# Layer 3 of a fused decoder: the filmed attention's first batch is begun inside the last two quads of the self attention

## What was changed

The norm of the first batch, the projections of the context, the first batch's queries and its first two score tiles are computed inside quads 6 and 7 of the self attention; the first two searches stand around its last DVE steps. The second batch's norm and queries stand between the later work of the first. Square roots of the first half are computed at the end of quad 6, with an instruction behind them that uses the exponential's table. Banks and places in the arena are chosen anew, and the last ring entries of the self attention get banks of their own.

```diff
@@ NarrowSelf.ring
-        return self.c.bank[4 if key == ("end", B - 1) else self.places[key] % 3]
+        last = {("sums", B - 1, 1): 3, ("spread", B - 1): 5, ("end", B - 1): 4}
+        return self.c.bank[last[key] if key in last else self.places[key] % 3]
@@ NarrowSelf.tensor, in the loop over the quads n (then is the filmed attention)
             scores(n + 1, "c", (1,))
+            if n == self.QUADS - 1:
+                then.ln.spread(pe, then.norm, 0)
             shifted(n, 1)
             scores(n + 2, "a", (0,))
-            weigh(n, 0)
+            if n == self.QUADS - 1:
+                then.proj[0].tensor(pe)
+            else:
+                weigh(n, 0)
+            if n == self.QUADS - 1:
+                then.score(pe, 0)
+                weigh(n, 0)
             turn_peaks(n + 1)
+            if n == 6:
+                then.ln.center(pe, then.norm, 0)
             scores(n + 2, "a", (1,))
...
             shifted(n, 2)
+            if n == 6:
+                self.wait_taken(pe, ("turn", self.QUADS - 1))
+                then.context.tensor(pe)
+            if n == self.QUADS - 1:
+                then.score(pe, 1)
...
             if n == 6:
+                pe.wait_ge(*then.context.done())
+                then.ln.deviate(pe, then.norm, 0)
                 turn_sums(1, 0)
@@ NarrowSelf.scalar, in the same loop
             exps(n, 1)
...
+            if n == 6:
+                then.ln.square(act, then.norm, 0)
+            if n == self.QUADS - 1:
+                then.copy_scores(act, 0)
             exps(n, 2)
+            if n == 6:
+                then.ln.prime()
+                then.roots(act, 0)
+                c.act_then(act, c.nc.scalar.activation(then.table_primer[:], c.const("eps"), ACT.Exp))
         take_out(self.QUADS - 1)
@@ NarrowSelf.vector
             if n == 6:
+                then.take_context(dve)
+                then.ln.take(dve, then.norm, 0)
                 invert(1, 0)
-        invert(1, 1)
+                then.invert_norms(dve, 0)
+                then.ln.scale(dve, then.norm, 0)
+                then.proj[0].vector(dve)
+                then.fill_film_const(dve)
+        then.search(dve, 0, {2: lambda: invert(1, 1)})
         divide(1)
-        add(1)
+        then.search(dve, 1, {1: lambda: add(1)})
@@ FilmedAttention.__init__ (work and k_heads move in the arena, norm and jobs get other banks)
-        jobs = []
+        self.proj = []
         for i in range(2):
-            jobs.append((self.q[:, 512 * i:512 * i + 512], c.par(s, "wq"), c.h[:, 512 * i:512 * i + 512], None,
-                         1.0))
-        self.proj = Projections(c, jobs, follows=True, norm=ln.done(self.norm), early=1)
+            job = (self.q[:, 512 * i:512 * i + 512], c.par(s, "wq"), c.h[:, 512 * i:512 * i + 512], None, 1.0)
+            self.proj.append(Projections(c, [job], follows=True, norm=ln.half_done(self.norm, i), at=[(self.norm["banks"][i], 0)]))
@@ FilmedAttention.tensor
-        self.ln.tensor(pe, self.norm, self.context.tensor)
-        self.proj.tensor(pe)
-        pe.wait_ge(self.k_ready, 4)
-        pe.wait_ge(*self.proj.done())
-        for t in range(NT):
...
-            if t == 0:
-                self.spread_second_norm(pe)
-            if 1 <= t <= 4:
-                self.taps.tensor(pe, t - 1)
+        self.spread_second_norm(pe, 0)
+        self.score(pe, 2)
+        self.score(pe, 3)
+        ln.center(pe, norm, 1)
+        self.taps.tensor(pe, 0)
+        ln.deviate(pe, norm, 1)
+        self.taps.tensor(pe, 1)
+        ln.spread(pe, norm, 1)
+        self.spread_second_norm(pe, 1)
+        self.turn_average(pe, 0)
+        self.proj[1].tensor(pe)
+        self.turn_average(pe, 1)
+        for t in range(TT, NT):
+            self.score(pe, t)
+            if t == 4:
+                self.taps.tensor(pe, 2)
+                self.taps.tensor(pe, 3)
@@ FilmedAttention.scalar (scale_by_sums is cut in two: sum_probs and divide_by_sums)
-        self.ln.scalar(act, self.norm)
-        for i in range(2):
-            c.nc.scalar.activation(self.rstd_in[:, i, :], c.bank[2 + i][:, 0:4], ACT.Sqrt, bias=c.const("eps_squared"),
-                                   scale=1.0 + EPS).then_inc(self.std_in_ready, 1)
-        self.copy_scores(act, 0)
+        self.copy_scores(act, 1)
...
+            if t == 1:
+                self.copy_scores(act, 2)
+                self.sum_probs(act, 0)
+                self.ln.square(act, self.norm, 1)
+                self.ln.prime()
+                self.roots(act, 1)
+                self.take_second_norm(act, 0)
+                self.divide_by_sums(act, 0)
@@ FilmedAttention.vector
-        self.ln.vector(dve, self.norm, self.take_context)
-        self.proj.vector(dve)
...
-        for t in range(NT):
+        ln, norm = self.ln, self.norm
+        ln.take(dve, norm, 1)
+        self.invert_norms(dve, 1)
+        self.search(dve, 2, {1: lambda: ln.scale(dve, norm, 1)})
+        self.proj[1].vector(dve)
+        for t in range(3, NT):
             self.search(dve, t)
```

More of the change, by code:

```diff
@@ L446, with __init__ @@
 class Projections:
-    def __init__(self, c, jobs, follows=False, norm=None, early=0):
-        self.c, self.jobs, self.follows, self.norm, self.early = c, jobs, follows, norm, early
+    def __init__(self, c, jobs, follows=False, norm=None, early=0, at=None):
+        self.c, self.jobs, self.follows, self.norm, self.early, self.at = c, jobs, follows, norm, early, at
         self.first = c.proj_count
@@ L461, in place @@
     def place(self, k, lhsT, rhs):
-        return self.c.bank[4 + k % 4][0:lhsT.shape[1], 0:rhs.shape[1]]
+        bank, column = self.at[k - self.first] if self.at else (4 + k % 4, 0)
+        return self.c.bank[bank][0:lhsT.shape[1], column:column + rhs.shape[1]]
     def tensor(self, pe):
@@ L2170, in __init__ @@
         self.places, self.taken = self.order()
+        self.ring_end = [self.places[key] % 3 for key in (("c", self.QUADS - 1, 3), ("turn", self.QUADS - 1))]
     def order(self):
@@ L2215, in wait_taken, with tensor @@
         engine.wait_ge(*self.ring_taken.at(self.taken[self.places[key]]))
-    def tensor(self, pe):
+    def tensor(self, pe, then):
         c, s = self.c, self.s
@@ L2345, in tensor, with scalar @@
         project(1)
-    def scalar(self, act):
+    def scalar(self, act, then):
         c, s = self.c, self.s
@@ L2430, in prepare_mask, with vector @@
         v.tensor_copy(self.mask[:, S - P:S], c.const("causal"))
-    def vector(self, dve):
+    def vector(self, dve, then):
         c, v, s = self.c, self.c.nc.vector, self.s
@@ L3107, with __init__ @@
     K_TOP = 32
-    def __init__(self, c, ln, index):
+    def __init__(self, c, ln, index, before):
         self.c, self.ln, self.index, s = c, ln, index, "l3x"
@@ L3117, in __init__ @@
         scratch = n1 + 4736 + 384
-        self.work = c.part(scratch, 2, 4 * L)
-        self.k_heads = c.part(scratch + 8 * L, 4, B * L)
+        self.work = c.part(n1 + 6656, 2, 4 * L)
+        self.k_heads = c.part(n1 + 12288, 4, B * L)
         self.k_ready = c.sem("l3x_k_ready")
@@ L3136, in __init__ @@
         self.taps_spectrum = c.part(scratch + 11264, 8, D)
-        self.norm = ln.use(c.x, c.h, (c.x_ready, 2 * index + 2))
+        self.norm = ln.use(c.x, c.h, (c.x_ready, 2 * index + 2), banks=(before.ring_end[0], 6),
+                           deviations=(before.ring_end[1], 7))
         self.rstd_in = c.peaks[:, 48:56].rearrange("p (i g) -> p i g", i=2)
@@ L3146, in __init__ @@
             jobs.append((self.v[0:L, b, :], c.ctx_t[0:CD, b * L:(b + 1) * L], c.par(s, "wv", CD), None, 1.0))
-        self.context = Projections(c, jobs)
-        jobs = []
+        context = before.ring_end[1]
+        self.context = Projections(c, jobs, at=[(context, 8), (context, 168), (context, 296)])
+        self.proj = []
         for i in range(2):
-            jobs.append((self.q[:, 512 * i:512 * i + 512], c.par(s, "wq"), c.h[:, 512 * i:512 * i + 512], None,
-                         1.0))
-        self.proj = Projections(c, jobs, follows=True, norm=ln.done(self.norm), early=1)
+            job = (self.q[:, 512 * i:512 * i + 512], c.par(s, "wq"), c.h[:, 512 * i:512 * i + 512], None, 1.0)
+            self.proj.append(Projections(c, [job], follows=True, norm=ln.half_done(self.norm, i), at=[(self.norm["banks"][i], 0)]))
         self.film_ready = c.sem("l3x_film_ready")
@@ L3186, in __init__ @@
         self.film_const = c.sb("film_const", [P, 4])
+        self.table_primer = c.sb("l3x_table_primer", [P, 1])
     def sync(self, sp, dft):
@@ L3195, in take_context @@
     def take_context(self, dve):
+        dve.wait_ge(self.c.proj_ready, self.context.first + 3)
         self.context.vector(dve)
@@ L3198, in take_context, with spread_second_norm, roots, invert_norms @@
         split_heads(self.c, self.k, self.k_heads, self.k_ready, "wide_heads")
-    def spread_second_norm(self, pe):
+    def spread_second_norm(self, pe, i):
         c = self.c
```

(87 more changed lines are left out.)

## The computation

```python
# layer 3; x: 2 batches of 512 tokens, 128 features; layernorm: (x - mean) / sqrt(var + 1e-5)
x = x + self_attention(layernorm(x))          # causal, 16 heads of width 8, softmax over keys, output projection
h = layernorm(x)                              # the filmed attention's input
q, k, v = h @ Wq, ctx @ Wk, ctx @ Wv          # 4 heads of width 32; 77 keys a batch, masked
scores = q @ k.T / sqrt(32)
attn = softmax over the 32 largest scores of each row, 0 elsewhere
c_t = mean of attn over the heads @ v, masked
z = film(layernorm(h, g, b), c_t)             # scale and shift by projections of c_t
y = film(s4d(z), c_t)                         # convolution with 512 taps by Fourier transforms
xt = h + y
xt = xt + gelu(layernorm(xt, g, b) @ W1 + b1) @ W2 + b2
x = x + layernorm(xt, g, b)
```

## The kernel as it stood

| | before |
|---|---|
| time, median of 3 runs (lowest to highest) | 1359.5 us (1355.67 to 1361.33) |
| time of the profiled execution | 1355.04 us |
| its span | 1353.2 us |
| PE busy | 1276.9 us, 94% |
| DVE busy | 698.7 us, 52% |
| ACT busy | 535.8 us, 40% |
| POOL busy | 259.0 us, 19% |
| chain that ended last | PE 89%, DVE 6%, ACT 3%, issue 1%, POOL 1% |
| mean granted PE clock | 0.953 |

### Its profile

The page is one execution under the profiler, slowest core; times in us unless marked ns, Lnnn a source line. Parts: engine busy times, 40 slices in busy tenths (PEclk is TensorE's granted clock), DMA queues, the critical chain, the costliest instruction groups (busy, mean ns, idle before and its releaser), DMA issues.

```text
span 1353.2 us, 19034 instructions
## 1 busy us (share of the span) xinstructions
PE 1276.9 (94%) x7006; PEld 703.1 (52%) x7006; DVE 698.7 (52%) x1913; ACT 535.8 (40%) x1234; POOL 259.0 (19%) x338
## 2 busy tenths in 40 slices
PE   7999999968999999999999989999999899999999
PEld 4764444446744444546546644344555467644443
DVE  5744333334555533477577654633567478235433
ACT  3355122224325322236336426433435536344233
POOL 0116000050101300000000201499723423000000
PEclk9999999969969999999999989999979977999999
DMA  7000100000000100100000000010110001000100
GB/s 287 1 1 4 62 29 24 17 34 2 2 1 0 34 33 17 47 1 2 1 1 2 1 1 1 0 63 16 53 73 1 1 1 56 1 0 0 47 31 16
DMA packets 8266, 32.65 MB, mean 24 GB/s; under 512 B 1296, under 2 KB 2416, under 8 KB 7536
## 3 DMA queue, kind: packets, MB, share of 16 engines
q1 hardware_dynamic: 8176, 31.46, 6.4%
HBM read 30.67 MB, written 0.52 MB: 23 GB/s over the span
## 4 chain that ended last, share of the span: by engine, by line
PE 89%; DVE 6%; ACT 3%; issue 1%; POOL 1%; DMA 0%; POOLq 0%; SPq 0%; DVEq 0%; ACTq 0%
PE bank L212 82%; PE bank L666 3%; DVE arena L1281 1%; PE bank L1878 1%; PE bank L693 1%; DVE arena L2049 1%; PE bank L855 0%; ACT ln_squares L319 0%; PE bank L1144 0%; PE bank L2256 0%; DMA early_params<-in_params_l0a 0%; DVE ln_centered L344 0%; ACT hidden L2374 0%; PE bank L1910 0%; DVE arena L491 0%
## 5 line engine op out<-in xcount | busy, mean ns | idle before, releaser
L2895 DVE TENSOR_TENSOR arena<-arena,bank 128x512 f32<-128x512 f32 (+1 forms) x240 | 160.5, 684 | 285.8 <-PE bank L212 167.2
L212 PE MATMUL bank<-arena 128*32 128x16 f32 (+14 forms) x1972 | 249.5, 416 | 24.7 <-DVE arena L2049 5.2
L212 PE MATMUL bank<-h,expert_weights 128*128 128x512 f32 (+1 forms) x536 | 264.9, 597 | 1.2 <-ACT arena L2773 1.2
L212 PE MATMUL bank<-arena,expert_weights 128*128 128x512 f32 (+1 forms) x480 | 237.8, 593 | 0.4 <-DVE arena L2895 0.4
L212 PEld LDWEIGHTS bank<-arena 32*128 32x128 f32 (+5 forms) x1972 | 143.9, 193 | 92.0 <-issue 30.7
L212 PEld LDWEIGHTS bank<-h,expert_weights 128*128 128x128 f32 (+1 forms) x536 | 99.8, 189 | 124.6 <-issue 117.3
L212 PEld LDWEIGHTS bank<-arena,expert_weights 128*128 128x128 f32 (+1 forms) x480 | 90.9, 190 | 109.1 <-issue 94.1
L2773 ACT ACTIVATE arena<-bank 128x512 f32<-128x512 f32 (+1 forms) x112 | 66.8, 596 | 198.1 <-PE bank L212 198.1
L212 PE MATMUL bank<-scaled_h,expert_weights 128*128 128x512 f32 x168 | 85.8, 592 | 0.0
L2773 ACT ACTIVATE arena<-bank,params_l3f 128x512 f32<-128x512 f32 x64 | 43.4, 687 | 77.4 <-PE bank L212 77.3
L2773 ACT ACTIVATE arena<-bank,params_l2f 128x512 f32<-128x512 f32 x64 | 43.4, 687 | 68.7 <-PE bank L212 68.6
(11 more groups left out here) (366 smaller groups left out, 1847.7 us busy)
## 6 DMA issues: line engine op xcount, KB each, us to landing
expert_weights<-in_l0f_experts SPq DMA_DIRECT2D x8, 768.0 KB, 4.6
expert_weights<-in_l1f_experts SPq DMA_DIRECT2D x8, 544.0 KB, 3.6
expert_weights<-in_l2f_experts SPq DMA_DIRECT2D x8, 512.0 KB, 3.5
early_params<-in_dft SPq DMA_DIRECT2D x2, 2048.0 KB, 10.4
expert_weights<-in_l3f_experts SPq DMA_DIRECT2D x8, 512.0 KB, 3.8
early_params<-in_params_l2a SPq DMA_DIRECT2D x1, 2061.5 KB, 10.7
params_l3x<-in_params_l3x SPq DMA_DIRECT2D x1, 1288.5 KB, 13.5
early_params<-in_params_l0x SPq DMA_DIRECT2D x1, 1024.5 KB, 7.0
```

What stands on the lines that cost most here:

```text
L212: return self.nc.tensor.matmul(out, lhsT, rhs, start=start, stop=stop, skip_group_check=True)
L2895: v.tensor_tensor(self.slot(k), self.slot(k), other, ALU.mult).then_inc(self.hidden_ready, 1)
```

## Expected

PE's chain through the search loop was taken to set the time. The terms -7.5 - 3 + 3 + 2 + 1 - 3 gave -7.5 us, so 1352 us, between 1343 and 1360; faster by over 0.5%: 0.54.

## Timing with the edit

Faster: a run takes 0.58% less time than it did.

The changed kernel took 1348.22 us (median of 5 runs, 1346.46 to 1353.64), against 1359.5 us before (5 runs, 1355.67 to 1361.68). The ratio is 0.9942, with a 95% interval from 0.9922 to 0.9962: 0.6% faster, some 8 us. Timed once more beside the experiments it took 1347.89 us, ratio 0.9944 (0.9919 to 0.9968). Executions of one kernel differ by more than this gain: of 26 of the kernel before that were timed beside four of these runs, two took 1348.20 and 1349.61 us, at a mean granted clock of 0.959 where the others had 0.951 to 0.956, and neither was profiled, so what they did otherwise is not known.

What follows compares the result with a forecast made beforehand.

Steps and rivals of the forecast that it cites:

- PE sets the pace of the search loop, and DVE's idle time is worth little: Search loop: PE's chain, 34.24 and 16.68 us with hardly a gap, decides; DVE's idle time alone would be worth some 12 us.
- The first batch's work leaves the path behind quad 7, 7.5 us: Behind quad 7: 5.5 us of PE's work and two score tiles of about 1 us each move away, 7.5 us less.
- Taps fill the waits of the second norm, 3 us: Second batch's norm, behind the quads: taps fill PE's waits there, 3 us less.
- The quads grow by 6 us: 3 in quad 6, 2 by ACT's tables, 1 by the last addition: Quads 6 and 7: costs of 3, 2 and 1 us; the other moved work falls into quad 7's idle time.
- The 2 us for ACT's tables: Ahead of the last quad's exponentials: ACT loads two more tables, 1.28 us each, of which 2 us were counted.
- The 1 us for the last addition: End of the self attention: the last addition to x waits 1 us longer behind half a search.
- The clock falls less over the norm and the loop because PE idles less, 3 us: Norm and search loop: PE idles less, so its clock should fall less, 3 us less by estimate.
- The strongest way it was said to be able to fail: 12 us of new waits on the last quads' chain: Quads 6 and 7: new PE and ACT waits add 12 us, clock stays low, 1364 us; slower by over 0.5%: 0.13.

## Review

### Why the prediction was right

The forecast was 1352 us with 7.5 us gained; 1348.22 us and about 8 us were measured. Its steps, one by one:

- **PE sets the pace of the search loop, and DVE's idle time is worth little.** Right. With a round less in each of the eight searches (6.6 us less for DVE up to the context's weighing) the kernel before kept all its stretches to 0.01 us, ratio 0.9993 (0.9975 to 1.0012). With the two early searches put back behind the last addition, the changed kernel lost 1.65 us of its 7.83.
- **The first batch's work leaves the path behind quad 7, 7.5 us.** Right, and well sized: the 32 products that moved had taken 7.81 us there. It is also what most of the gain hangs on: with all early work put back behind the quads, 5.29 of the 7.83 us were lost, 3.45 us of it PE's busy time for the same products and 1.84 us idle time.
- **Taps fill the waits of the second norm, 3 us.** Right in kind, too large: PE's idle time there fell by 1.66 us, from 2.34 to 0.68.
- **The quads grow by 6 us: 3 in quad 6, 2 by ACT's tables, 1 by the last addition.** The stretch up to the output projection grew by 4.67 us: 1.32 in quad 6, 3.21 in quad 7, 0.14 behind it. Quad 6 was said to have almost no gap; PE had waited 1.28 us there for POOL, and the new work (2.60 us more of busy time) filled that wait. Quad 7 was taken for a place with idle time enough. It had 1.53 us of idle time, PE got 3.37 us more to do there, and 1.37 us were idle all the same: 0.88 us for the copied queries, 0.50 us for POOL. The 2 us for ACT's tables do not show: the chain of waits is PE's through quad 6 and on to the queries' copy. The 1 us for the last addition does: with the searches put back, it came 0.76 us sooner.
- **The clock falls less over the norm and the loop because PE idles less, 3 us.** The premise failed. PE idled less there, and the mean granted clock did not rise: 0.72 and 0.70 before, 0.71 and 0.67 after. The products that stayed in that stretch took 1.61 us less. The larger part came behind it: the context's weighing and the first film projections ran at 1.00 where it had been 0.62, 5.94 us and not 8.40. That hangs on the order of the taps, not on fuller quads. With all early work behind the quads and the taps' last two quarters still back to back, the stretch took 6.17 us; with these quarters a turn apart it took 9.21 us, and the four stretches together were 3.60 us longer.
- **The strongest way it was said to be able to fail: 12 us of new waits on the last quads' chain.** It did not come: the stretch grew by 4.67 us, and the 6.86 us of moved products account for more than that.
- **Not foreseen:** 1.04 us came back at the end. PE now reaches the first transform of tokens ahead of ACT, whose copy of the tokens stands behind the scaling of a search's probabilities; the wait is 1.72 us and was 0.68. DVE's searches, without a say before, stand on the chain there now.

The sum is +4.67 - 11.08 - 2.46 + 1.04 = -7.83 us. Of this, 6.73 us are that PE was busy for less time with the same products, 2.14 us are less idle time, and 1.04 us came back. All but 0.89 us of the 6.73 lie where the granted clock was below 1.00 before (by the means, some 38 us at the lower level before, 24 us after). So the main cause of the measured gain is that PE's products met the slow clock less, brought about by the early place (without it 5.29 us were lost) and by the order of the taps (without it 3.60 us). That the total was met so closely is luck in part: the growth of the quads was put too high, the filled waits and the loop's clock too favourably, and 2.46 us gained and 1.04 us lost behind the loop stood in no term.

### What to carry to other kernels

When the engine that sets the time is nearly full, moving its work pays only by what it does to that engine's idle time and to the speed of its instructions, so add up both. Here 32 products that left stretches with a mean clock of 0.72 and 0.70 for one at 1.00 took 6.86 us in place of 7.81, and all products from the quads to the taps' transform together took 6.73 us less. Idle time of another engine was worth little by itself here: two searches in 9 us of DVE's brought 1.65 us. Taking some of that engine's work away for one run (a round less in each search) shows whether it has a say. When work is moved between stages, keep an eye on the order of small products ahead of wide ones, and look at the engine that comes second, which may take a part of the gain back.

### What the runs showed of the hardware

PE's clock fell to its lower level (0.50 of 2.4 GHz, 1.2 GHz) while PE was busy without a gap. In the changed kernel the first quarter of the taps, 64 products of 16 columns, begins at 1094.32 us, and PE has been busy since the output projection at 1087.97:

```profile
1094.32:1098.34 4.02, 4.02 (x63) 4.02 (x62) 1.79 (x11) 2.11 (x3) 0.00 (x0) 1.00 0.02 4
1098.34:1108.58 10.24, 10.24 (x96) 10.15 (x95) 4.91 (x37) 5.36 (x21) 3.95 (x4) 0.50 0.00 1
```

In all eight traces, every fall of the clock from the first quarter of the taps up to their transform came inside such a quarter, but for one that came 0.7 us behind one. The quarter itself does not get longer: with the quarters apart the last one took 4.30 us at a clock of 0.50, and in the kernel before one took the same 4.30 us at a mean clock of 0.90:

```profile
1115.76:1120.06 4.30, 4.30 (x65) 4.26 (x64) 4.13 (x36) 3.87 (x19) 1.85 (x2) 0.90 0.02 4
```

So the taps lose nothing by the slow clock, and the wide products behind them do. The busy share does not tell this; the granted clock does. The kernels whose last two quarters stand back to back, all variants of the changed one, had a clock of 1.00 again for the film's first projections (5.94 and 6.17 us); with the quarters a turn apart, and in the kernel before with four and with three rounds in a search, it was at 0.56 and 0.62. It was near: in the changed kernel the clock rose 0.88 us ahead of the first of these products, which begins at 1126.53 us:

```profile
1120.64:1125.65 5.01, 5.01 (x21) 3.83 (x19) 4.20 (x38) 2.52 (x13) 1.73 (x2) 0.50 0.03 7
1125.65:1126.53 0.88, 0.21 (x2) 0.00 (x1) 0.88 (x8) 0.64 (x2) 0.08 (x1) 1.00 0.02 5
```

Why the two orders differ was not settled further.

In the Trainium skill, "TensorE: Matmul & The Clock Gate", Part 1: The HAM clock gate, the clock gate is said to let through either all or half of the pulses. The rows agree: stretches inside one state show 0.50 or 1.00, and the values between belong to stretches that hold a change.

A change of ACT's table cost 1.28 us (1068.73 and 1070.83 us of the changed kernel), and the next activation began 0.01 to 0.02 us behind the load. The Trainium skill, "ScalarE: Activation LUTs", What ACT_TABLE_LOAD costs, gives about 1283 ns for the load, with which the trace agrees, and some 1380 ns more for a drain. No row here shows such a drain: the activation ahead of the first load ended 0.02 us before it.
